# A second buffer for V's weights, placed in the output weights' room, with one V projection at every even step of the attention and loads in groups of four pieces

## The chip, the cores and the metric

The program runs on the 8 NeuronCores of one Trainium2 chip, each core on one sequence of the batch, with no exchange between them. The time of a run is that of its slowest core, in microseconds of the device. The kernel before takes 1385.93 us (median of 3 runs, 1385.89 to 1386.15). A step, below, is one tile of 128 queries of one head.

## The reference, cut to what matters

For each core's x of 2048 tokens x 2048 features, with 16 heads of 128:

```python
y = _layernorm(x)
q, k, v = (einsum('bsd,hed->bhse', y, W) for W in (W_Q, W_K, W_V))
pattern = softmax(where(causal, -1e9, (q @ k.T) / sqrt(128)))
x = x + einsum('bhse,hde->bsd', pattern @ v, W_O)
# second layer: layer norm, 8 experts of rank 64, each token takes its most probable one
h = einsum('nd,erd->ner', _layernorm(x), A)
x = x + (einsum('ner,eor->neo', h, B) / 64)[chosen expert] * its probability
```

## The kernel before

Three stages follow each other. The first (up to 109.7 us of the profile) normalizes 16 tiles of x, turns them by TensorE into `xnT`, which holds the whole normalized input in SBUF as bf16, and computes V of heads 0 and 1 and most of Q and K of head 0. The second (to about 1041 us) is the attention: 16 heads of 16 steps each, numbered 16*h + k. The third multiplies by the output weights and runs the experts. The change touches the second, and the places in memory that the first uses.

**TensorE's order in the attention** is written out by hand. At each step TensorE runs `scores` of one tile (one or two chunks of up to 1024 keys, into three PSUM buffers `sc` in turn), then the units that `units_at(h, k)` names, then at eight steps of a head a `pv` (the product with V for two tiles). In a head's order even k are the tiles of 8 and more (two chunks, `pbig`), odd k the small ones (`psmall`). Units are a `qk` (16 matmuls of 512 columns: a quarter of Q or K of the next head, at every odd k up to head 13) or a `v` (16 matmuls of 256 columns: one tile of V of the next pair of heads). Of the 16 v units of a pair the kernel before runs six in the even head, at k = 4, 6, ..., 14, and ten in the odd head, at k = 0, 1, ..., 8 and 10; so an even head has none at k = 0 and 2, an odd one none at 12 and 14, and at k = 1, 3, 5, 7 of an odd head a v unit and a qk unit stand together. Head 12 has no v unit; pair 7 (heads 14 and 15) is made in heads 13 and 14. The `pv` of pairs of tiles p = 7, 0, 6, 1, 5, 2 stand at steps 6, 7, 10, 11, 14, 15 of their head, p = 4 and 3 at steps 2 and 3 of the next one (18 and 19 in `PV_A`).

**PSUM** has two more buffers, `acc`, that all units and `pv` take in turn (`acc_banks`). `claim` makes TensorE wait until what the buffer last held has been copied out by ScalarE (`v_evac`, `qk_evac`, `z_evac`).

**The softmax** of a step goes from VectorE (`row_max`) to ScalarE (`exps`) to VectorE (`normalize`, which stands behind the row_max of the next step) to SyncE's queue, which turns the block by a DMA transpose into `pT` (`p_turn`). `scores` waits for the exponentials of the third chunk before it (`s_exp`, n - 2), `pv` for the transposes of its two tiles. ScalarE copies a lone v unit of a big tile's step ahead of that step's exponentials ("early"), and a `pv` of a big tile's step with no unit ahead of them too ("free"); all other copies come behind them.

**The weights** are loaded and cast from float32 to bf16 by GpSimd's queue in pieces of 128 KB, issued in a fixed order; at each step GpSimd first waits for the exponential of the step's first chunk (`at_step`). V's weights have one buffer of 8 pieces, `wvp`. So `load_v(pair, 0)` waits until all v units of the pair before are through (`v_mm`), five pieces follow in the last four steps of the odd head and three in steps 0 to 2 of the even head; the first v unit of the next pair, at step 4, waits for all eight (`wv_ld`). The pieces of K's and Q's weights stand at k = 3 to 6 (even head) or 0 to 3 (odd head) and 8 to 11, those of the output weights and of the experts' weights (96 in all) two a step at the steps left. Ahead of the attention GpSimd issues `load_qk(3, 0..3)`, whose first piece waits for unit 6 of head 0's Q and K, and then the eight pieces of pair 1.

In the first stage `xst` (48 KB) and `xnb` (12 KB, at offset 48 KB) lie in the room of the output weights (64 KB).

Of the kernel before, what the change touches and what calls it, by code (L numbers as in the profile page):

```python
# [7 lines left out]
BF16 = mybir.dt.bfloat16  # L8
# [26 lines left out]
QK_REST = ((0, 0), (0, 1), (0, 2), (0, 3), (1, 3), (1, 0), (1, 2), (1, 1))  # L35
P3 = (7, 6, 8, 9, 5, 4, 10, 11, 3, 2, 12, 13, 1, 0, 14, 15)
# [66 lines left out]
def units_at(h, k):  # L103
    units = []
    if h == 15:
        if k in (0, 1, 5, 7):
            units.append(("qk", 15, {0: 4, 1: 5, 5: 6, 7: 7}[k]))
        elif k == 2:
            units.append(("v", 7, 15))
        elif k in (8, 10, 12, 14):  # L110
            units.append(("o", 0, k // 2 - 4))
    elif h == 14:
        tiles = {4: 8, 5: 9, 6: 10, 8: 11, 10: 12, 12: 13, 14: 14}
        if k < 4:
            units.append(("qk", 15, k))
        elif k in tiles:
            units.append(("v", 7, tiles[k]))
    else:
        if h == 13 and k % 2 == 0:
            units.append(("v", 7, k // 2))  # L120
        elif h < 12 and h % 2 == 0 and k % 2 == 0 and k >= 4:
            units.append(("v", h // 2 + 1, k // 2 - 2))
        elif h < 12 and h % 2 == 1:
            tiles = {0: 6, 1: 7, 2: 8, 3: 9, 4: 10, 5: 11, 6: 12, 7: 13, 8: 14, 10: 15}
            if k in tiles:
                units.append(("v", (h + 1) // 2, tiles[k]))
        if k % 2:
            units.append(("qk", h + 1, k // 2))
    return units
# [25 lines left out]
def build_program():  # L155
# [17 lines left out]
    with es:  # L173
# [16 lines left out]
        wv_ld = sem("wv_ld")  # L190
# [160 lines left out]
        def _(pe):  # L351
# [8 lines left out]
            def v_unit(pair, tile):  # L360
                b = claim(("v", pair, tile))
                if tile == 0:
                    pe.wait_ge(wv_ld, 16 + 128 * pair)
                j, c = tile // 4, (tile % 4) * 128
                for dc in range(DC):
                    mm = pe.matmul(acc[b][:, 0:256], xnT[:, j, dc, c:c+128], wvp[:, dc, :],  # L366
                                   start=(dc == 0), stop=(dc == DC-1))
                mm.then_inc(v_mm, 1)
                freed[b] = (v_ev, 16 * pair + tile + 1)
# [51 lines left out]
            def out_proj(i, dmc):  # L421
# [15 lines left out]
                for h in range(NH):  # L437
                    z = zin[:, i // 2 % 2, h, c:c+128] if h < 15 else z15[:, p, c:c+128]
                    mm = pe.matmul(o_bank(i, dmc), z, woT[:, dmc, h, :], start=(h == 0), stop=(h == NH-1))  # L439
# [260 lines left out]
        def _(act):  # L700
# [7 lines left out]
            def v_evac(pair, tile):  # L708
                act.wait_ge(v_mm, 16 * pair + tile + 1)
# [84 lines left out]
        def _(pool):  # L794
# [35 lines left out]
            def load_v(pair, q):  # L830
                if pair and q == 0:
                    pool.wait_ge(v_mm, 16 * pair)
                pool.dma_start(out=wvp[:, 2*q:2*q+2].rearrange("p c e -> p (c e)"),
                               in_=wv_d[pair, :, 512*q:512*q+512]).then_inc(wv_ld, 16)

            def load_wo(i):
                if i >= 64:
                    c = (i - 64) // 2 * 512
# [3 lines left out]
                h, c = i // 4, i % 4  # L842
                pool.dma_start(out=woT[:, c, h, :], in_=wo_d[h*128:(h+1)*128, c*512:c*512+512]).then_inc(wo_ld, 16)
# [38 lines left out]
            pool.dma_start(out=wvp[:].rearrange("p c e -> p (c e)"), in_=wv_d[0]).then_inc(wv_ld, 16)  # L882
# [23 lines left out]
            for h in range(14):  # L906
                for k in range(16):
                    at_step(h, k)
                    if h % 2 == 0:
                        if h and h < 14 and k < 3:  # L910
                            load_v(h // 2 + 1, 5 + k)
                        elif 3 <= k < 7:
                            load_qk(2 * h + 4, k - 3)
                        elif 8 <= k < 12:
                            load_qk(2 * h + 5, k - 8)
                        elif pieces < 96:
                            load_wo(pieces)
                            pieces += 1
                            if pieces < 96:
                                load_wo(pieces)  # L920
                                pieces += 1
                    else:
                        if k < 4:
                            load_qk(2 * h + 4, k)
                        elif 8 <= k < 12:
                            load_qk(2 * h + 5, k - 8)
                        elif k >= 12 and h < 12:
                            if k == 12:
                                load_v((h + 3) // 2, 0)
                            load_v((h + 3) // 2, k - 11)  # L930
                        elif pieces < 96:
                            load_wo(pieces)
                            pieces += 1
                            if pieces < 96:
                                load_wo(pieces)
                                pieces += 1
# [172 lines left out]
```

## Time and profile before

| | us |
|---|---|
| median of the timed runs | 1385.93 |
| the profiled execution | 1380.91 |
| its span on the slowest core (7) | 1379.4 |
| spans of cores 0 to 6 | 1374.2, 1378.7, 1369.8, 1377.7, 1379.1, 1373.1, 1372.1 |
| start of head 0, 2, 8, 10, 12 on core 7 | 109.68, 232.86, 592.46, 711.13, 830.0 |

The granted clock of TensorE was 0.990 of full speed on core 7 (0.990 to 0.996 on the eight). A row of the timeline gives the start of a group of like instructions, the time from its first start to its last end, the engine, the line and the tiles, and in brackets how long the engine stood idle before it and what ended that. A unit's row overlaps the next one's start by some 0.2 us, as matmuls are pipelined.

### The profile page before, as it was taken

The numbers are of one execution on the slowest core, as the hardware profiler recorded it, in microseconds if no ns is written. First come the engines' busy times: TensorE is split into PE (matmuls) and PEld (weight loads), VectorE is DVE, ScalarE is ACT, GpSimd is POOL, SyncE is SP. The second block draws the span as 40 slices with busy tenths as digits, with TensorE's granted clock in tenths as the row PEclk, the third lists the DMA queues.
The fourth block names the chain that finished last, engine by engine and source line by source line (L and its number), as shares of the span: only waits on it lengthen the run. The fifth ranks groups of instructions, "written<-read, shape, count | busy, mean of one in ns | idle before, by whom it ended". The sixth has DMA issues, their size and how long they took to land.

```text
span 1379.4 us, 26133 instructions; the slowest of 8 cores (1369.8 to 1379.4 us)
## 1 busy us (share of the span) xinstructions
PE 1302.0 (94%) x8256; PEld 760.0 (55%) x8256; DVE 759.0 (55%) x1600; ACT 575.3 (42%) x1218; POOL 254.4 (18%) x523
## 2 busy tenths in 40 slices
PE   2897999999999999999999999999789999999998
PEld 2664665566566556656656664565444444444443
DVE  5744546545654655565465556655665444544445
ACT  2543545544554554555465555555543101101010
POOL 2213211121121111211111011000002123233122
PEclk9999999999999999999999999999999999999999
DMA  8909999999998998999898559863986988786853
GB/s 248 287 32 134 107 133 134 130 127 130 131 142 113 140 140 128 120 141 137 122 137 120 95 93 154 134 103 83 186 157 164 138 169 150 139 161 119 158 123 138
DMA packets 396148, 189.47 MB, mean 137 GB/s; under 512 B 329680, under 2 KB 379600, under 8 KB 393968
## 3 DMA queue, kind: packets, MB, share of 16 engines
q1 hardware_dynamic: 345920, 114.74, 49.7%
q0 software_dynamic: 50096, 73.07, 33.7%
q8 instruction: 71, 1.16, 0.4%
q14 instruction: 61, 0.50, 0.1%
HBM read 121.18 MB, written 28.84 MB: 109 GB/s over the span
## 4 chain that ended last, share of the span: by engine, by line
PE 80%; DMA 7%; DVE 4%; ACT 4%; issue 4%; SPq 1%; POOL 0%; DVEq 0%; ACTq 0%; POOLq 0%
PE acc L377 28%; PE sc L439 15%; PE acc L366 14%; PE sc L397 7%; PE acc L414 7%; PE sc L456 4%; DMA pT<-pbig 3%; ACT pbig L739 2%; DVE negm L571 2%; PE acc L476 2%; PE sc L476 2%; DMA xst<-x 2%; DMA wvp<-wv 1%; SPq L982 1%; DMA wqk<-wk 1%
## 5 line engine op out<-in xcount | busy, mean ns | idle before, releaser
L377 PE MATMUL acc<-xnT,wqk 128*128 128x512 bf16 x2048 | 468.8, 382 | 5.5 <-DMA wqk<-wk 3.2
L571 DVE TENSOR_REDUCE negm<-sc 128x1 f32<-128x1024 f32 (+7 forms) x256 | 241.7, 985 | 202.1 <-PE sc L397 187.3
L377 PEld LDWEIGHTS acc<-xnT,wqk 128*128 128x128 bf16 x2048 | 197.6, 99 | 229.2 <-issue 16.0
L739 ACT ACTIVATE pbig<-sc,nmx 128x1024 bf16<-128x1024 f32 (+7 forms) x256 | 235.3, 926 | 71.2 <-DVE nmx L574 70.5
L366 PE MATMUL acc<-wvp,xnT 128*128 128x256 bf16 x2048 | 248.4, 275 | 7.8 <-DMA wvp<-wv 7.7
L366 PEld LDWEIGHTS acc<-wvp,xnT 128*128 128x128 bf16 x2048 | 196.4, 99 | 39.1 <-issue 12.4
L439 PE MATMUL sc<-woT,zin 128*128 128x512 bf16 x900 | 204.0, 379 | 0.0
L397 PE MATMUL sc<-kT,qT 128*128 128x512 bf16 (+3 forms) x640 | 160.7, 348 | 17.8 <-ACT pbig L739 15.1
L414 PE MATMUL acc<-pT,vs 128*128 128x256 bf16 x1024 | 135.2, 276 | 13.7 <-DMA pT<-pbig 11.1
L439 PEld LDWEIGHTS sc<-woT,zin 128*128 128x128 bf16 x900 | 87.9, 98 | 105.3
L565 DVE TENSOR_REDUCE nmx<-sc 128x1 f32<-128x256 f32 (+7 forms) x128 | 96.6, 754 | 64.3 <-PE sc L401 64.1
L710 ACT ACTIVATE vs<-acc 128x256 bf16<-128x256 f32 x128 | 49.3, 385 | 186.3 <-PE acc L366 186.0
L414 PEld LDWEIGHTS acc<-pT,vs 128*128 128x128 bf16 x1024 | 99.8, 99 | 41.1 <-issue 16.3
L597 DVE TENSOR_TENSOR xt<-sc,xt 128x512 f32<-128x512 f32 x60 | 41.4, 691 | 129.9 <-PE sc L439 127.1
L739 ACT ACTIVATE psmall<-sc,nmx 128x256 bf16<-128x256 f32 (+7 forms) x128 | 95.2, 744 | 25.8 <-DVE nmx L565 17.7
L397 PEld LDWEIGHTS sc<-kT,qT 128*128 128x128 bf16 x640 | 56.4, 98 | 66.4 <-issue 31.6
L590 DVE TENSOR_SCALAR pbig<-pbig,rinv 128x1920 bf16<-128x1920 bf16 (+7 forms) x128 | 81.5, 637 | 14.0 <-DVE rinv L585 0.6
L747 ACT ACTIVATE gb<-xt,nmr,rstd 128x2048 bf16<-128x2048 f32 x16 | 33.5, 2097 | 132.9 <-POOL nmr L816 132.9
L720 ACT ACTIVATE kT<-acc 128x512 bf16<-128x512 f32 x64 | 38.3, 598 | 104.9 <-PE acc L377 104.9
L823 POOL DMA_DIRECT2D wqk<-wq x60 | 31.9, 532 | 233.1 <-ACT pbig L739 180.1
L583 DVE TENSOR_TENSOR ssum<-sums 128x1 f32<-128x1 f32 x128 | 20.2, 158 | 92.0 <-ACT pbig L739 91.0
L823 POOL DMA_DIRECT2D wqk<-wk x56 | 29.6, 529 | 197.2 <-ACT pbig L739 166.7
(81 smaller groups left out, 1109.6 us busy)
## 6 DMA issues: line engine op xcount, KB each, us to landing
xst<-x SPq DMA_DIRECT2D x15, 1024.0 KB, 17.7
out<-xt POOLq DMA_DIRECT2D x60, 256.0 KB, 3.6
xt<-x POOLq DMA_DIRECT2D x52, 256.0 KB, 11.9
woT<-wo POOLq DMA_DIRECT2D x64, 128.0 KB, 6.2
wqk<-wq POOLq DMA_DIRECT2D x60, 128.0 KB, 4.0
zd<-zs SPq DMA_DIRECT2D x120, 64.0 KB, 3.3
wvp<-wv POOLq DMA_DIRECT2D x56, 128.0 KB, 4.9
wqk<-wk POOLq DMA_DIRECT2D x56, 128.0 KB, 3.9
```

What stands on the lines that cost most here:

```text
L366: mm = pe.matmul(acc[b][:, 0:256], xnT[:, j, dc, c:c+128], wvp[:, dc, :], start=(dc == 0), stop=(dc == DC-1))
L377: mm = pe.matmul(acc[b][:, 0:512], wqk[:, n % 3, dc, :], xnT[:, j, dc, :], start=(dc == 0), stop=(dc == DC-1))
L397: mm = pe.matmul(sc[n % 3][:, o:o+k1-k0], qT[h % 2][:, tile*128:(tile+1)*128], kT[h % 2][:, k0:k1], start=True, stop=(k1 < keys))
L414: pe.matmul(acc[b][:, 0:256], vs[(h // 2) % 2][:, blk, e0:e0+128], blocks[:, blk, :], start=(blk == 0), stop=False)
L439: mm = pe.matmul(o_bank(i, dmc), z, woT[:, dmc, h, :], start=(h == 0), stop=(h == NH-1))
L456: mm = pe.matmul(h_bank, gT[:, i % 2, dc, :], faT[:, dc, :], start=(dc == 0), stop=(dc == DC-1))
L476: mm = pe.matmul(y_bank[dmc], hmT[:, i % 2, q, :], fbB[:, q, dmc*512:(dmc+1)*512], start=(q == 0), stop=(q == 3))
L565: dve.tensor_reduce(nmx[:, r:r+1], sc[n % 3][:, 0:keys], axis=AX.X, op=ALU.max, negate=True).then_inc(s_max, 1)
L571: then_own(dve.tensor_reduce(negm[:, r, c:c+1], sc[n % 3][:, 0:min(1024, keys - 1024 * c)], axis=AX.X, op=ALU.max, negate=True))
L590: dve.tensor_scalar(rows, rows, rinv[:, q:q+1], None, op0=ALU.mult).then_inc(s_nrm, 1)
L739: act.activation(p_rows(seq)[:, 1024*c:1024*c+w], sc[n % 3][:, 0:w], AF.Exp, bias=nmx[:, seq % 4:seq % 4 + 1], accum_out=sums[:, seq % 4, ...
L823: pool.dma_start(out=wqk[:, n % 3, 4*q:4*q+4].rearrange("p c e -> p (c e)"), in_=src[n // 2, :, 512*q:512*q+512]).then_inc(wqk_ld[n % 3], 16)
```

## The change

V's weights get a second buffer: `wvp[0]` lies in the last 8 KB of the output weights' room, `wvp[1]` where the one buffer was; pair n uses `wvp[n % 2]`. The output weights are laid out head by head, so that the last 8 KB are those of heads 14 and 15; these eight pieces are loaded last, in head 12, behind a wait for pair 6's v units. `xnb` moves to the room of the probabilities. Each of heads 0 to 11 runs one v unit at each even k, in the order `V_SEQ`, which begins with tiles 10 and 11, because V's buffer still serves the last `pv` of the head before in steps 2 and 3; `pv` now waits for all 16 tiles of a pair (pairs 1 to 6). Pair n+2's weights are loaded during the heads that make pair n+1. GpSimd's order in every head is four pieces of K at k = 0 to 3, four of V at 4 to 7, four of Q at 8 to 11, and two a step of the output weights' list at 12 to 15.

```diff
+V_SEQ = (10, 11, 0, 1, 2, 3, 4, 5, 6, 7, 8, 9, 12, 13, 14, 15)
+def v_index(pair, tile):
+    return V_SEQ.index(tile) if 1 <= pair <= 6 else tile
+def v_need(pair, last):
+    return 16 * pair + (16 if 1 <= pair <= 6 else last + 1)
...
-        elif h < 12 and h % 2 == 0 and k % 2 == 0 and k >= 4:
-            units.append(("v", h // 2 + 1, k // 2 - 2))
-        elif h < 12 and h % 2 == 1:
-            tiles = {0: 6, 1: 7, 2: 8, 3: 9, 4: 10, 5: 11, 6: 12, 7: 13, 8: 14, 10: 15}
-            if k in tiles:
-                units.append(("v", (h + 1) // 2, tiles[k]))
+        elif h < 12 and k % 2 == 0:
+            units.append(("v", h // 2 + 1, V_SEQ[8 * (h % 2) + k // 2]))
...
-        woT = put("woT", [128, NJ, NH, 512], BF16, at_wo)
+        woT = put("woT", [128, NH, D], BF16, at_wo)
-        xnb = put("xnb", [128, 3, D], BF16, at_wo + 48 * KB)
+        xnb = put("xnb", [128, 3, D], BF16, at_p)
-        wvp = put("wvp", [128, DC, 256], BF16, at_w + 12 * KB)
+        wvp = [put(f"wvp{i}", [128, DC, 256], BF16, at) for i, at in enumerate((at_wo + 56 * KB, at_w + 12 * KB))]
...
-                if tile == 0:
-                    pe.wait_ge(wv_ld, 16 + 128 * pair)
+                if v_index(pair, tile) == 0:
+                    pe.wait_ge(wv_ld[pair % 2], 16 + 128 * (pair // 2) if pair % 2 == 0 else 128 * (pair // 2 + 1))
...
-                pe.wait_ge(v_ev, 16 * (h // 2) + 2 * p + 2)
+                pe.wait_ge(v_ev, v_need(h // 2, 2 * p + 1))
...
-                if pair and q == 0:
-                    pool.wait_ge(v_mm, 16 * pair)
+                if pair >= 2 and q == 0:
+                    pool.wait_ge(v_mm, 16 * (pair - 1))
...
-                if i >= 64:
-                    c = (i - 64) // 2 * 512
+                if 56 <= i < 88:
+                    c = (i - 56) // 2 * 512
...
+                if i == 88:
+                    pool.wait_ge(v_mm, 112)
+                piece = i if i < 56 else i - 32
...
+                    if k < 4:
+                        load_qk(2 * h + 4, k)
+                    elif k < 8:
+                        if h < 12:
+                            load_v(h // 2 + 2, 4 * (h % 2) + k - 4)
+                    elif k < 12:
+                        load_qk(2 * h + 5, k - 8)
+                    elif pieces < 88 or (h >= 12 and pieces < 96):
+                        load_wo(pieces)
+                        load_wo(pieces + 1)
+                        pieces += 2
```

The 21 lines of the old order of loads that the last block replaces are in the function printed above.

## Rows read from the trace of the kernel before

**Rows 1.** The page: busy time of the engines; windows: span, busy time by engine, clock, DMA.
```profile
PE 1302.0 (94%) x8256; PEld 760.0 (55%) x8256; DVE 759.0 (55%) x1600; ACT 575.3 (42%) x1218; POOL 254.4 (18%) x523
...
588.80:646.00 57.20, 54.45 (x353) 33.02 (x352) 33.32 (x73) 31.32 (x74) 10.19 (x19) 1.00 0.97 138
646.00:707.50 61.50, 61.11 (x417) 39.44 (x416) 32.62 (x71) 30.86 (x72) 12.13 (x23) 1.00 0.87 126
```

**Rows 2.** TensorE's waits, whole span: for whom, us in total, times, longest.
```profile
PE sc L397 <- ACT pbig L739: 15.1, 21, 2.3
PE acc L414 <- DMA pT<-pbig: 11.1, 8, 4.4
PE acc L366 <- DMA wvp<-wv: 7.7, 4, 2.2
...
PE acc L377 <- ACT zs L727: 2.4, 6, 0.4
```

**Rows 3.** Timeline of TensorE, core 7, places in heads 2, 4, 8, 9, 12 and 15.
```profile
248.16 3.15 PE L366 MATMUL acc<-wvp,xnT 128*128 128x256 bf16 x16 [2.16 <-DMA wvp<-wv]
...
361.29 2.08 PE L414 MATMUL acc<-pT,vs 128*128 128x256 bf16 x9 [1.19 <-DMA pT<-pbig]
...
598.38 0.54 PE L397 MATMUL sc<-kT,qT 128*128 128x512 bf16 x2 [0.51 <-ACT pbig L739]
...
663.76 3.61 PE L377 MATMUL acc<-xnT,wqk 128*128 128x512 bf16 x16 [0.39 <-ACT zs L727]
...
861.24 1.58 PE L414 MATMUL acc<-pT,vs 128*128 128x256 bf16 x13 [1.53 <-DMA pT<-pbig]
...
1028.12 1.36 PE L414 MATMUL acc<-pT,vs 128*128 128x256 bf16 x11 [1.44 <-DMA pT<-pbig]
```

**Rows 4.** The same for core 4, step 2 of head 12.
```profile
838.09 2.03 PE L414 MATMUL acc<-pT,vs 128*128 128x256 bf16 x9 [1.83 <-DMA pT<-pbig]
```

**Rows 5.** Timeline of TensorE, core 7, head 0 from its first scores to step 7.
```profile
110.54 0.22 PE L401 MATMUL sc<-maskU,idb 128*128 128x128 bf16 x1
...
115.54 0.54 PE L397 MATMUL sc<-kT,qT 128*128 128x512 bf16 x2 [0.51 <-ACT pbig L739]
...
120.63 0.59 PE L397 MATMUL sc<-kT,qT 128*128 128x512 bf16 x2 [0.78 <-ACT pbig L739]
121.62 0.48 PE L397 MATMUL sc<-kT,qT 128*128 128x512 bf16 x2 [0.40 <-ACT pbig L739]
...
122.31 1.91 PE L366 MATMUL acc<-wvp,xnT 128*128 128x256 bf16 x16
124.05 0.38 PE L397 MATMUL sc<-kT,qT 128*128 128x512 bf16 x1
...
134.88 3.36 PE L414 MATMUL acc<-pT,vs 128*128 128x256 bf16 x15 [4.44 <-DMA pT<-pbig]
...
138.57 4.04 PE L377 MATMUL acc<-xnT,wqk 128*128 128x512 bf16 x16
142.44 0.27 PE L414 MATMUL acc<-pT,vs 128*128 128x256 bf16 x1
```

**Rows 6.** Timeline of GpSimd, core 7: the issues around the start of head 0.
```profile
105.68 2.21 POOL L823 DMA_DIRECT2D wqk<-wq  x4 [19.30 <-PE acc L377]
107.86 4.25 POOL L833 DMA_DIRECT2D wvp<-wv  x8
```

**Rows 7.** Tile wvp on core 7: the last two issues of pair 1, and their landing.
```profile
L833 POOL DMA_DIRECT2D wvp<-wv x2: 610/614/618, 111.0 to 111.5; - x2
...
DMA to landing us min/median/max: 9.0/9.8/10.7
```

**Rows 8.** Tile wvp on core 5: all eight issues of pair 1, and their landing.
```profile
L833 POOL DMA_DIRECT2D wvp<-wv x8: 557/590/618, 106.1 to 109.7; - x8
...
DMA to landing us min/median/max: 4.9/6.4/8.0
```

**Rows 9.** The page: DMA issues, median us from issue to landing.
```profile
pT<-pbig SPq DMA_TRANSPOSE x128, 5.8
```

More of the change, by code:

```diff
@@ L189, in build_program @@
         wqk_ld = [sem(f"wqk_ld{i}") for i in range(3)]
-        wv_ld = sem("wv_ld")
+        wv_ld = [sem(f"wv_ld{i}") for i in range(2)]
         wo_ld = sem("wo_ld")
@@ L438, in out_proj @@
                     z = zin[:, i // 2 % 2, h, c:c+128] if h < 15 else z15[:, p, c:c+128]
-                    mm = pe.matmul(o_bank(i, dmc), z, woT[:, dmc, h, :], start=(h == 0), stop=(h == NH-1))
+                    mm = pe.matmul(o_bank(i, dmc), z, woT[:, h, dmc*512:(dmc+1)*512], start=(h == 0), stop=(h == NH-1))
                 mm.then_inc(o_mm, 1)
@@ L708, in v_evac @@
             def v_evac(pair, tile):
-                act.wait_ge(v_mm, 16 * pair + tile + 1)
+                act.wait_ge(v_mm, 16 * pair + v_index(pair, tile) + 1)
                 act.activation(vs[pair % 2][:, tile, :], acc[bank_of[("v", pair, tile)]][:, 0:256],
@@ L830, in load_v @@
             def load_v(pair, q):
-                if pair and q == 0:
-                    pool.wait_ge(v_mm, 16 * pair)
-                pool.dma_start(out=wvp[:, 2*q:2*q+2].rearrange("p c e -> p (c e)"),
-                               in_=wv_d[pair, :, 512*q:512*q+512]).then_inc(wv_ld, 16)
+                if pair >= 2 and q == 0:
+                    pool.wait_ge(v_mm, 16 * (pair - 1))
+                pool.dma_start(out=wvp[pair % 2][:, 2*q:2*q+2].rearrange("p c e -> p (c e)"),
+                               in_=wv_d[pair, :, 512*q:512*q+512]).then_inc(wv_ld[pair % 2], 16)
             def load_wo(i):
-                if i >= 64:
-                    c = (i - 64) // 2 * 512
+                if 56 <= i < 88:
+                    c = (i - 56) // 2 * 512
                     dst, src = (fbb_d, fb_d) if i % 2 else (fab_d, fa_d)
@@ L841, in load_wo @@
                     return
-                h, c = i // 4, i % 4
-                pool.dma_start(out=woT[:, c, h, :], in_=wo_d[h*128:(h+1)*128, c*512:c*512+512]).then_inc(wo_ld, 16)
+                if i == 88:
+                    pool.wait_ge(v_mm, 112)
+                piece = i if i < 56 else i - 32
+                h, c = piece // 4, piece % 4
+                pool.dma_start(out=woT[:, h, c*512:c*512+512], in_=wo_d[h*128:(h+1)*128, c*512:c*512+512]).then_inc(wo_ld, 16)
             def load_z(j, q):
@@ L881, in _ @@
             pool.wait_ge(x_q[2], 16)
-            pool.dma_start(out=wvp[:].rearrange("p c e -> p (c e)"), in_=wv_d[0]).then_inc(wv_ld, 16)
+            pool.dma_start(out=wvp[0][:].rearrange("p c e -> p (c e)"), in_=wv_d[0]).then_inc(wv_ld[0], 16)
             for e in range(NE):
@@ L908, in _ @@
                     at_step(h, k)
[L909 to L936, printed above, removed]
+                    if k < 4:
[9 more added lines that the diff above has]
+                        pieces += 2
             g_scale(0)
```

4 lines of the change are left out of this document (2 added, 2 removed).

## The prediction

> **What bounds the kernel now.** I read the busy times first: TensorE is busy for 94% of the span, no other engine for more than 55%. The windows of one even and one odd head (heads 8 and 9) say the same of the attention: TensorE works 54.45 of 57.20 us and 61.11 of 61.50 us [rows 1]. So the even head has 2.75 us of idle TensorE, the odd head 0.39, and VectorE and ScalarE are at some 33 and 31 us in both, far from binding. Only what TensorE waits for can be won, as its work stays the same: 128 units of V, 128 of Q and K, the same scores and products.
>
> Then I read TensorE's waits [rows 2]: exponentials 15.1 us, the transposed probabilities 11.1 us, V's weights 7.7 us, a copy of z 2.4 us. The timeline says where they lie [rows 3, 5], and they repeat with the pattern of units. In heads 2, 4, 6, 8 and 10 there is a wait of about 0.51 us for an exponential at step 2, where no v unit stands between two large scores (the row at 598.38 is one of five). At the first v unit of a pair, step 4 of the even head, TensorE waits up to 2.2 us for weights that could be fetched only once the one buffer was free (row at 248.16, one of four on this core). Late in an odd head and at step 2 of the next, where v units are missing, the product with V waits for its transpose (1.19 us at 361.29, 1.83 us on core 4 [rows 4]). At step 3 of an odd head the qk unit, directly behind a v unit, waits 0.39 us for the copy of z (row at 663.76, one of six). The clock adds to it: after a wait the granted clock is at its lower level for a stretch, 1.2 instead of 2.4 GHz, so a v unit took 3.15 us instead of 1.91 and nine matmuls 2.08 us, where thirteen take 1.58 at full clock [rows 3, 5].
>
> **The change part by part, on core 7.** *V's weights.* From pair 2 on the eight pieces are issued during the two heads before the one that needs them, into a buffer free since the end of the pair before last, so the added waits on `v_mm` are met when GpSimd comes to them. The last piece is issued some 9 steps, over 30 us, ahead of its use; the slowest landing seen is 10.7 us [rows 7]. The wait of 7.7 us goes [rows 2].
>
> *V units at every even step.* An even head gets two more units (k = 0 and 2), an odd head two fewer; both then have the spacing of an even head's steps 4 to 15. A unit holds TensorE for 1.74 us (122.31 to 124.05 in rows 5). The scores at step 2 come 1.74 us later than before, against a wait of 0.51: that goes, five times, 2.5 us. The product with V at step 2 of an even head gets three units more ahead of it (steps 14, 0 and 2), 5.2 us of cover for waits of at most 1.83 us; the one at step 14 of an odd head gets those of steps 12 and 14, 3.5 us. So of the 11.1 us of waits for large transposes I take off all but three: 4.44 at the start (below), 1.53 in head 12 and 1.44 in head 15, where no unit is added [rows 2, 3, 5]. That leaves 3.7 us removed. No v unit stands ahead of a qk unit in the same step any more: 2.4 us. Two places at the low clock go with their waits: 3.15 - 1.91 = 1.2 us, and 2.08 - 9/13 x 1.58 = 1.0 us, together 2.2. Sum removed: 7.7 + 2.5 + 3.7 + 2.4 + 2.2 = 18.5 us.
>
> What is late next? With the v unit at step 2, the second product (step 3) claims the buffer of the first, which ScalarE copies only behind step 2's two exponentials, as that copy is no longer put ahead. TensorE gives this some 6.3 us (unit, product, qk unit), the row maxima and exponentials need about 5.5 by the pattern at steps 6 and 10 of even heads, which show no such wait. I take 0; were it late by the 0.39 us of today's wait, it would cost 0.39 x 12 = 4.7 us.
>
> *Loads.* A head now issues 20 pieces in some 57.8 us where the busiest head before issued 21 in 57.2. Two output-weight pieces a step in steps 12 to 15 beside v units is what even heads do today. Moving K's pieces to k = 0 to 3 meets no wait (the unit that frees their buffer ran in step 15 of the head before). GpSimd's queue holds nothing else in the attention, and SyncE's order is unchanged. The large transposes land 5.8 us after issue [rows 9], and all `pv` now have the cover that those of even heads have today. The last eight output-weight pieces land in head 12, three heads ahead of their use. The other place of `xnb`, the layout of `woT` and the wait for all 16 tiles of V (met a head earlier) cost 0.
>
> *The start of head 0.* This is the price. The first v unit of pair 1 moves from step 4 to step 0, but its weights don't come earlier: GpSimd issues them behind the wait for unit 6 of head 0, from 107.86 to 112.1 [rows 6], and the last landed 10.7 us after 111.5, at 122.2 [rows 7]. TensorE's v unit at step 4 began at 122.31, so it was just in time. Now TensorE is ready for that unit at about 110.6, when the first scores end [rows 5], and waits 11.7 us. Nothing else moves then: scores of step 1 are queued behind it, VectorE's normalize behind their maximum, ScalarE's exponentials behind the copy of this very unit ("early"), GpSimd's next loads behind those exponentials, SyncE's transposes behind the normalize. In return what was waiting before is done by the time it is needed: 0.51 + 0.78 + 0.40 of waits for exponentials, 4.44 for the transpose, and the low clock after it, (3.36 - 15/13 x 1.58) + (4.04 - 3.61) = 2.0 us [rows 3, 5], 8.1 in all. The long wait brings its own low clock; I take 1.5 us, near the 1.2 of one v unit above. Stringing the durations together from 122.3 (three big scores 0.9, 0.9 and 0.8, four qk units of 3.45, four v units, one product, 1.5 for the clock) brings the end of step 7's qk unit to about 149.6, which with the two added v units taken off (3.5) is 146.1 against 142.44 [rows 5]: +3.7 us; the list of waits would say 11.7 + 1.5 - 8.1 = 5.1. I take +4. Bounds: if the weights land as soon as on the best core, 8.0 us after the last issue [rows 8], the wait is 9.0 and the price +1; if the transpose is late by its 4.4 us again and the clock costs 3.4, it is +10.
>
> The DMA page of the Trainium skill (DMA: Bandwidth & Descriptors, Anatomy of one DMA) fits a GpSimd-issued transfer by about 2.0 us plus bytes over 436 GB/s. By it the last piece would land some 3 us after 112.1, the wait at step 0 would be about 4 us, and this step would be a gain of about 4. The rows disagree, with 8.0 to 10.7 us after issue for pieces queued behind eleven others on all eight cores at once [rows 7, 8], and they decide.
>
> *Sum.* 18.5 - 4 = 14.5 us less. The profiled execution of 1380.91 becomes 1366.4. The timed median stands 5.0 us above the profiled execution; I keep that distance: 1385.93 - 14.5 = 1371.4. The other cores near 1379 us have the same pattern, and those that start with a shorter transposition wait are up to 10 us faster already.
>
> **Rivals.** *A: the cover is not enough.* V's weights stop being waited for, but with TensorE faster the transposes and exponentials are late again by as much as now. For it: the DMA engines are 87 to 97% busy in the two windows [rows 1]. Against it: even heads' later steps have this very density and no regular wait. Removed then: 7.7 + 2.4 + 1.2, less the price at its upper end of 10: about 1 us, or 7 with the price I take. Time 1379 to 1385.
>
> *B: slower, by the transposes of steps 12 and 14.* The eight output-weight pieces stand in steps 12 to 15 of every head, ahead of the product at step 2, whose cover in odd heads shrinks by the unit at step 1. If the pieces delay a transpose by as much as those of the start did, 4.44 us [rows 5] against a margin of about 3, it costs 1.4 us and, with the low clock, 2.6 a head, in 11 heads 29 us: 1400. It decides the sign from 14.5 / 11 = 1.3 us a head. Against it: even heads do the same today, and the following odd head's step 2 shows no wait.
>
> *C: TensorE, with fewer gaps, is granted less clock.* If the mean clock on core 7 fell from 0.990 by 0.01, 1302 us of busy TensorE [rows 1] would grow by 13 and the gain be gone: 1384. Against it: in the windows the odd head with 99% busy TensorE has a clock of 1.00. The page TensorE: Matmul & The Clock Gate of the Trainium skill (Part 1, the limiter's warning) says that a die with three cores of dense matmuls falls to 13/16 of the clock; eight cores at 0.990 do not bear it out here.
>
> *D: the start is everything.* The two pipelines that feed step 0 to 7 recover more slowly than I string together, at the upper price of 10 while all else goes as forecast: 8.5 us less, 1377.4.
>
> **Chances.** Forecast (1366 to 1375) 0.68, D 0.12, A 0.10, B 0.06, C 0.04. Up to +10 at the start, and 20 us removed instead of 18.5, give the range 1365 to 1380. A measurement of this kernel tells 0.2%, 2.8 us, from no change: faster 0.87 (forecast, D, most of A), within it 0.06 (the rest of A, part of C), slower 0.07.
>
> **What would show it.** In the profile after: a first v unit of head 0 with a wait of 9 to 12 us for V's weights, and no other wait for them; no wait for an exponential at step 2 of heads 2 to 10, none of the copy of z at step 3; two heads of the middle taking some 115.5 us where two took 118.7 [rows 1]; `pv` waits for transposes only in heads 12 and 15. Regular `pv` waits at step 2 would show B or A, a clock under 0.98 in the middle C. The forecast falls if the middle gains less than 10 us or the start costs more than 10.

## The result and the profile after

The changed kernel takes 1368.04 us (median of 9 runs) where the kernel before takes 1387.86 (median of 10, with the first three of 1385.93 among them): 0.9862 of its time, 95% interval 0.9838 to 0.9887, so 1.1 to 1.6% faster. The profiled execution took 1365.77 us, its slowest core, now core 6, 1364.2, against 1380.91 and 1379.4 before. So the traces differ by 15.1 us, the medians by 19.8. In some executions of these kernels the four cores of one die show a lower granted clock, down to 0.811, and the time is longer (one of the ten before, 1605.31 us): the ratios and the times of the experiments below leave these out.

TensorE's waits over the whole span of the kernel after (for whom, us in total, times, longest), the answer to [rows 2]:

```profile
PE sc L492 <- ACT xnb L710: 27.9, 11, 13.5
PE sc L402 <- ACT pbig L744: 11.3, 12, 2.6
PE acc L371 <- DMA wvp<-wv: 11.3, 1, 11.3
PE acc L419 <- DMA pT<-pbig: 3.4, 3, 2.1
```

The four waits for V's weights have become a single one, of 11.3 us. The waits for large transposes have fallen from 11.1 us in 8 places to 3.4 in 3, those for exponentials from 15.1 in 21 to 11.3 in 12, and the line for the copy of z is gone. The windows of heads 8 and 9 (span, busy TensorE, weight load, VectorE, ScalarE, GpSimd, clock, DMA), to be held against [rows 1]:

```profile
580.30:637.70 57.40, 57.03 (x380) 36.23 (x386) 33.33 (x72) 31.20 (x73) 10.44 (x21) 1.00 1.04 130
637.70:695.10 57.40, 57.03 (x379) 36.30 (x385) 33.32 (x72) 31.30 (x73) 10.45 (x21) 1.00 0.93 133
```

Both heads now take 57.40 us with TensorE busy for 57.03, where they took 57.20 and 61.50 with 2.75 and 0.39 idle. Every head from 1 to 11 takes 57.4 us on all eight cores, measured between the starts of the first scores. Head 0 is the exception (timelines of TensorE and of GpSimd, core 6):

```profile
109.91 0.22 PE L406 MATMUL sc<-maskU,idb 128*128 128x128 bf16 x1
121.43 3.57 PE L371 MATMUL acc<-wvp,xnT 128*128 128x256 bf16 x16 [11.31 <-DMA wvp<-wv]
...
143.67 1.80 PE L419 MATMUL acc<-pT,vs 128*128 128x256 bf16 x15
```

```profile
107.23 4.25 POOL L838 DMA_DIRECT2D wvp<-wv  x8
127.18 0.54 POOL L828 DMA_DIRECT2D wqk<-wk  x1 [15.70 <-ACT pbig L744]
```

The weights are issued at the old time, and everything stands until they have landed: GpSimd's next load comes 15.7 us later, because it waits for an exponential that waits for this very unit. What the wait does to the clock is seen in windows of core 6 (columns as above; the last three are the granted clock, DMA share and GB/s, and a clock of 1.00 is 2.4 GHz):

```profile
110.00:113.00 3.00, 0.12 (x2) 0.00 (x0) 2.25 (x3) 0.00 (x0) 1.48 (x3) 0.79 1.10 99
113.00:117.00 4.00, 0.00 (x0) 0.00 (x0) 0.00 (x0) 0.00 (x0) 0.00 (x0) 0.50 1.01 123
...
121.00:125.00 4.00, 3.57 (x17) 2.49 (x18) 0.00 (x0) 0.00 (x0) 0.00 (x0) 0.50 0.00 0
125.00:129.00 4.00, 3.85 (x20) 1.90 (x19) 1.44 (x4) 3.07 (x8) 0.86 (x2) 0.95 0.11 7
```

The idle TensorE is at its lower level (0.50, 1.2 GHz), the whole first v unit runs at it, 3.57 us instead of 1.91, and the clock is back to 2.4 GHz some time after 125 us. In return the product with V of step 6 starts at 143.67 with no wait, where it waited 4.44 us before [rows 5].

Core 7 before was one of three cores with so long a wait there. Core 0 before:

```profile
132.96 1.80 PE L414 MATMUL acc<-pT,vs 128*128 128x256 bf16 x15 [1.83 <-DMA pT<-pbig]
```

On cores 3, 4 and 7 this wait was 4.4 to 5.4 us and head 0 took 61.7 to 62.1 us; on the other five it was 0.3 to 1.8 us and head 0 took 55.1 to 56.6. Now head 0 takes 66.4 to 71.4 us, with two v units (3.5 us) more. So each core against itself pays 1.1 to 12.2 us there, 7.4 in the mean of the eight.

### The profile page after: what moved, and what is told of

It reads as the page before. It is cut to its first block, busy times and chain, and to the rows that moved or that the text cites. A ratio compares the mean times of both kernels' runs of the same rounds, so it can differ in the third digit from the quotient of the medians.

```text
span 1364.2 us, 25988 instructions; the slowest of 8 cores (1354.2 to 1364.2 us)
## 1 busy us (share of the span) xinstructions
PE 1285.8 (94%) x8111; PEld 759.8 (56%) x8256; DVE 760.1 (56%) x1600; ACT 575.0 (42%) x1218; POOL 252.2 (18%) x523
## 3 DMA queue, kind: packets, MB, share of 16 engines
q1 hardware_dynamic: 345920, 114.74, 47.6%
## 4 chain that ended last, share of the span: by engine, by line
PE 85%; DMA 6%; DVE 3%; issue 3%; ACT 2%; POOL 1%; SPq 0%; DVEq 0%; ACTq 0%; POOLq 0%
PE acc L382 31%; PE acc L371 15%; PE sc L444 13%; PE sc L402 8%; PE acc L419 8%; PE sc L461 4%; PE acc L481 2%; PE sc L481 2%; DMA gT<-gb 2%; DMA xst<-x 2%; DVE negm L576 1%; DMA pT<-pbig 1%; ACT pbig L744 1%; PE sc L406 1%; DMA wqk<-wk 1%
## 5 line engine op out<-in xcount | busy, mean ns | idle before, releaser
L382 PE MATMUL acc<-xnT,wqk 128*128 128x512 bf16 x1967 | 459.0, 381 | 7.7 <-DMA wqk<-wk 3.4
L371 PE MATMUL acc<-wvp,xnT 128*128 128x256 bf16 x2048 | 246.9, 274 | 11.4 <-DMA wvp<-wv 11.3
L402 PE MATMUL sc<-kT,qT 128*128 128x512 bf16 (+2 forms) x608 | 155.9, 347 | 15.2 <-ACT pbig L744 11.3
L744 ACT ACTIVATE psmall<-sc,nmx 128x256 bf16<-128x256 f32 (+7 forms) x128 | 95.0, 743 | 23.1 <-DVE nmx L570 22.1
L723 ACT ACTIVATE qT<-acc 128x512 bf16<-128x512 f32 x64 | 38.2, 597 | 73.8 <-PE acc L382 73.8
## 6 DMA issues: line engine op xcount, KB each, us to landing
xt<-x POOLq DMA_DIRECT2D x52, 256.0 KB, 11.3
```

Source lines behind the costliest of these rows:

```text
L382: mm = pe.matmul(acc[b][:, 0:512], wqk[:, n % 3, dc, :], xnT[:, j, dc, :], start=(dc == 0), stop=(dc == DC-1))
L402: mm = pe.matmul(sc[n % 3][:, o:o+k1-k0], qT[h % 2][:, tile*128:(tile+1)*128], kT[h % 2][:, k0:k1], start=True, stop=(k1 < keys))
L744: act.activation(p_rows(seq)[:, 1024*c:1024*c+w], sc[n % 3][:, 0:w], AF.Exp, bias=nmx[:, seq % 4:seq % 4 + 1], accum_out=sums[:, seq % 4, ...
```

## The experiments

All ratios are to the kernel before on the same chip, with the 95% interval.

| run | V's buffers | v units | loads | ratio |
|---|---|---|---|---|
| the change | two | even spacing | regular | 0.9862 (0.9838 to 0.9887) |
| v1_first | two | even spacing | regular, pair 1 early | 0.9747 (0.9730 to 0.9764) |
| tail13 | two | even spacing | as v1_first, none of the output weights in head 12 | 0.9752 (0.9728 to 0.9777) |
| new_units_old_loads | two | even spacing | old places | 0.9871 (0.9826 to 0.9916) |
| swap_q_wo | two | even spacing | output weights at 8 to 11 | 0.9866 (0.9846 to 0.9886) |
| burst_wo | two | even spacing | output weights all at 14 | 0.9914 (0.9865 to 0.9963) |
| swap_loads | two | even spacing | output weights at 4 to 7, V at 12 to 15 | 0.9993 (0.9973 to 1.0012) |
| buffer_tail | two | old | old places, none of the output weights in head 12 | 0.9923 (0.9897 to 0.9950) |
| buffer_only | two | old | old places | 0.9959 (0.9941 to 0.9976) |
| old_units | two | old | regular | 1.0027 (0.9994 to 1.0060) |
| one_buffer | one | even spacing | V's eight pieces at 14 | 1.0341 (1.0317 to 1.0366) |

### The price of the start: v1_first

```diff
-            for q in range(4):
-                load_qk(3, q)
             for q in range(8):
                 load_v(1, q)
+            for q in range(4):
+                load_qk(3, q)
```

> The changed kernel, with one swap ahead of the attention: GpSimd issues the eight pieces of V's weights of pair 1 before the four pieces that wait for unit 6 of head 0's Q and K, so some 20 us earlier (from about 86 us instead of 108). My theory (the start of head 0 is the price of the change, 11.3 us of idle TensorE and one v unit at the low clock): the wait at step 0 is gone, head 0 takes 57.4 us like the others instead of 66 to 69, and the time is 10 to 13 us under the changed kernel, ratio to the kernel before near 0.977. Rival (the idle time at step 0 only pays in advance what the exponentials and the transpose of head 0's first steps cost anyway, as they did before the change): the waits come back at steps 2, 4 and 6, head 0 takes 62 us or more, and the gain is 5 us or less.

Measured: 1354.05 us, 1.15% of the time of before under the change (0.9862 - 0.9747), some 16 us, or 14.0 between the medians, where 10 to 13 had been expected. GpSimd issues the weights as soon as the last normalization is done, and the v unit follows the first scores at once (GpSimd, then TensorE, core 2, the slowest):

```profile
85.39 4.32 POOL L838 DMA_DIRECT2D wvp<-wv  x8 [0.16 <-issue]
```

```profile
109.39 0.22 PE L406 MATMUL sc<-maskU,idb 128*128 128x128 bf16 x1
109.45 1.91 PE L371 MATMUL acc<-wvp,xnT 128*128 128x256 bf16 x16
```

Head 0 takes 55.8 us on all eight cores, against 66.4 to 71.4 in the changed kernel. The early waits don't come back, so the rival falls: with the even spacing, head 0's exponentials and transposes are in time by themselves. This version is faster than both kernels.

### The buffer without the spacing: old_units, buffer_only, buffer_tail

The units of the kernel before, with the second buffer. old_units keeps the new order of loads:

```diff
-        elif h < 12 and k % 2 == 0:
-            units.append(("v", h // 2 + 1, V_SEQ[8 * (h % 2) + k // 2]))
+        elif h < 12 and h % 2 == 0 and k % 2 == 0 and k >= 4:
+            units.append(("v", h // 2 + 1, k // 2 - 2))
+        elif h < 12 and h % 2 == 1:
+            tiles = {0: 6, 1: 7, 2: 8, 3: 9, 4: 10, 5: 11, 6: 12, 7: 13, 8: 14, 10: 15}
+            if k in tiles:
+                units.append(("v", (h + 1) // 2, tiles[k]))
```

> The second buffer and the new loads alone: the v units stand where they stood before the change (six in the even head from step 4, ten in the odd head). My theory (buffer and spacing each remove their own waits): no wait for V's weights, but the waits of step 2 (exponential), step 3 of odd heads (copy of z) and of pv for transposes stay. Two middle heads take 118.7 - 2.3 = 116.4 us, against 114.8 with the new units, so 9 to 10 us of the gain for the buffer and 9 to 12 us for the spacing, less the price of the start, which is absent here: time 9 to 11 us under the kernel before. Rival (the weights' wait only moves: pv waits for transposes and exponentials take it up): two middle heads stay at 118 us or more and the time is within 3 us of the kernel before.

A miss: 1390.39 us, ratio 1.0027, where 9 to 11 us less had been expected. The wait for V's weights is gone from heads 2 to 10, but at step 2 of these heads the product with V now waits longer than the weights ever made it wait (timeline of core 5, step 2 of head 4; before, 1.19 us stood at this place, [rows 3]):

```profile
357.74 2.08 PE L423 MATMUL acc<-pT,vs 128*128 128x256 bf16 x9 [3.22 <-DMA pT<-pbig]
```

Two things had changed at once: TensorE comes to that product earlier, and eight output-weight pieces instead of V's five now stand at steps 12 to 15 ahead of it. buffer_only gives the loads their old places back:

```diff
+                        elif k >= 12 and h < 10:
+                            if k == 12:
+                                load_v((h + 5) // 2, 0)
+                            load_v((h + 5) // 2, k - 11)
```

> The second buffer with the v units and the order of loads of the kernel before: V's pieces stand at the same steps (12 to 15 of odd heads, 0 to 2 of even ones) but for one pair later, pair 2's in head 0 at steps 0, 1, 2 and 7 in place of output-weight pieces. It asks why the second buffer with the new loads and old units gained nothing (1.0027 of the kernel before, with waits of 2 to 4 us of pv for its transpose at step 2 of even heads). Theory now (the eight output-weight pieces at steps 12 to 15 of odd heads delayed the transpose of step 14 while no v unit covered it): with V's five pieces there as before, these waits are back at 0.2 to 1.8 us, the weights' wait is gone, time 8 to 11 us under the kernel before (ratio 0.992 to 0.994). Rival (without the wait for V's weights TensorE comes to that pv earlier in any case, and it waits there instead): waits of 2 us and more at step 2 or 14 here too, and a ratio within 0.997 to 1.003.

Measured 1383.39 us, ratio 0.9959: between the two expectations. Heads 2 to 10 did get shorter (an even head takes 55.3 us at best, where it took 56.7 before), but head 12 took 49.2 to 56.3 us instead of 46.7 to 49.4. Eight output-weight pieces had slid into it, four of them at its first steps, and head 12 has no v units to cover a late transpose (GpSimd and TensorE, core 1):

```profile
828.28 2.22 POOL L855 DMA_DIRECT2D woT<-wo  x4 [17.13 <-ACT pbig L748]
```

```profile
845.38 3.36 PE L423 MATMUL acc<-pT,vs 128*128 128x256 bf16 x15 [4.30 <-DMA pT<-pbig]
```

buffer_tail moves these pieces on to head 13 and changes nothing else:

```diff
-                        elif pieces < 88 or (h >= 12 and pieces < 96):
+                        elif pieces < 88 or (h >= 13 and pieces < 96):
```

> The second buffer alone (old units, old places of the loads), as in the run buffer_only, but with the last eight output-weight pieces in head 13 instead of head 12. That run gained 0.4% where 0.6 to 0.8% had been expected; its even heads 2 to 10 were 1.7 us shorter or more, but its head 12 took 49 to 58 us against 47 to 50 before. Theory (the buffer by itself is worth the weights' wait, 9 to 10 us, and the pieces that it pushed into head 12 took half of it back): head 12 at 47 to 48 us, ratio 0.991 to 0.994. Rival (the wait moves to the transposes in all heads): head 12 changes nothing, 0.995 to 0.997.

Measured 1376.44 us, ratio 0.9923, head 12 at 46.7 to 47.6 us. So the buffer alone is worth 0.8%, about 10.7 us, if the loads that it displaces go where there is cover, 0.4% if they land in head 12, and nothing if they stand in front of the transposes of an uncovered step.

One cost is still in these two ratios. Head 0, which took at most 62.1 us before, took 64.1 to 65.6 us on five cores of buffer_only and 64.8 to 65.2 on four of buffer_tail, with waits of up to 8.2 us for the transpose at step 6 (here core 6 of buffer_only):

```profile
139.56 3.36 PE L423 MATMUL acc<-pT,vs 128*128 128x256 bf16 x15 [8.16 <-DMA pT<-pbig]
```

Both runs load pieces of pair 2 in head 0 where the kernel before loads output weights. That this is the cause was not tried, nor was this pattern with pair 1's weights issued early, so 0.8% need not be all that the buffer alone can give.

### The spacing without the regular loads: new_units_old_loads

The edit is the loads' part of buffer_only on the changed kernel.

> The second buffer and the new v units, with the order of loads of the kernel before (V's pieces one pair ahead, as in the run with the old units; in this one GpSimd's first V piece at step 12 has to wait until the unit of step 14, so five pieces come close together). Theory (the even spacing covers the transposes whatever the order of loads, the regular pattern itself brings nothing as long as each piece comes early enough): heads 1 to 11 take 57.4 us, time within 3 us of the changed kernel, ratio 0.984 to 0.988. Rival (the regular pattern carries a part of the gain): waits of pv for transposes at steps 6, 10 or 14 behind the output-weight pieces of steps 4 to 7 and behind the bunched V pieces, heads 58 to 60 us and a ratio over 0.990.

Measured 1371.09 us, ratio 0.9871. On seven cores heads 1, 2, 4 and 6 to 11 take 57.4 to 57.6 us, on core 5 head 1 takes 58.9 and head 3 60.9; heads 3 and 5 elsewhere take up to 59.3, and head 12 takes 51.8 to 55.9 us where the change has 46.8 to 47.4, for the reason just seen. The expectation held for the time, and for the heads but for heads 3 and 5: from head 1 to 11 the even spacing carries the gain, not the order of loads. What the regular order gives is a head 12 without output-weight pieces at its first twelve steps, and heads 3 and 5 without their small waits.

### Where the output weights may stand: swap_loads, swap_q_wo, burst_wo, tail13

```diff
-                    elif k < 8:
+                    elif 8 <= k < 12:
+                        load_qk(2 * h + 5, k - 8)
+                    elif k >= 12:
                         if h < 12:
-                            load_v(h // 2 + 2, 4 * (h % 2) + k - 4)
-                    elif k < 12:
-                        load_qk(2 * h + 5, k - 8)
+                            load_v(h // 2 + 2, 4 * (h % 2) + k - 12)
```

> The changed kernel with two groups of loads exchanged: output weights (two pieces a step) at steps 4 to 7, V's weights (one a step) at steps 12 to 15. My theory (the place of the loads is free as long as the products with V have the cover of the even spacing): heads 1 to 11 stay at 57.4 us and the time is within 2 us of the changed kernel. Rival (the pattern of loads matters for the transposes): waits of pv for transposes appear at steps 10, 11 or 2 and heads become 0.3 us or more longer, 3 us in all.

A miss for both: 1388.39 us, ratio 0.9993. The whole gain is gone, but not by the rival's mechanism (waits of core 1):

```profile
PE acc L371 <- DMA wvp<-wv: 21.7, 6, 11.0
PE acc L419 <- DMA pT<-pbig: 14.3, 6, 6.2
```

My edit left the last piece of V's weights one step of lead: heads 2, 4, 6, 8 and 10 wait for it at step 0, 1.63 to 3.64 us each on this core, 10.7 us beside the 11.0 of the start; these heads took 59.0 to 64.0 us over the cores. And the output-weight pieces at steps 4 to 7 also stood in head 12, where two products with V waited 6.21 and 3.96 us on this core; head 12 took 52.2 to 60.8 us over the cores. In heads 1 to 11 the products waited 0.3 to 1.0 us at three places.

swap_q_wo avoids the first error: output weights at steps 8 to 11, Q's pieces at 12 to 15, half a head before their use.

```diff
-                    elif k < 12:
-                        load_qk(2 * h + 5, k - 8)
+                    elif k >= 12:
+                        load_qk(2 * h + 5, k - 12)
```

> The changed kernel with the output-weight pieces at steps 8 to 11 (two a step) and Q's pieces at 12 to 15, which are needed only at step 9 of the next head. The earlier exchange put V's last pieces one step ahead of their use and so cost 1.6 to 3.6 us a pair, and output-weight pieces at steps 4 to 7 delayed the transposes of head 12, which has no v units. Theory (only the lead of a piece and missing cover cost time, not the place of the output-weight pieces): heads 1 to 11 at 57.4 us, time within 3 us of the changed kernel, ratio 0.984 to 0.989, with a wait of 1 to 4 us more in head 12. Rival (pieces of the output weights are only harmless at steps 12 to 15): waits of pv at steps 14 and 15 in the heads with v units, 0.3 us or more a head.

Measured 1370.77 us, ratio 0.9866, as the change; most heads from 1 to 11 take 57.4 us (single ones up to 61.7 on core 1, by a wait of 2.85 us at step 14), and head 12 51.4 to 55.3, 4 to 8 us more than in the change where 1 to 4 had been expected.

burst_wo issues all eight pieces of a head at step 14:

```diff
-                    elif pieces < 88 or (h >= 12 and pieces < 96):
-                        load_wo(pieces)
-                        load_wo(pieces + 1)
-                        pieces += 2
+                    elif k == 14 and (pieces < 88 or (h >= 12 and pieces < 96)):
+                        for piece in range(pieces, pieces + 8):
+                            load_wo(piece)
+                        pieces += 8
```

> The changed kernel with all eight output-weight pieces of a head issued at step 14, one behind the other, instead of two a step at steps 12 to 15: the strongest form of rival B, pieces queued in front of the transpose of step 14 that the product at step 2 waits for. Theory (cover of about 16 us against 11 to 12 that the chain needs, so 3 to 4 us of delay are free): the eight pieces take some 6 to 8 us of the queues, the transpose is late by up to 4 us over its usual landing, and pv at step 2 waits 0 to 2 us in some heads: ratio 0.986 to 0.997. Rival B: it waits 4 us in each head, with the low clock 6: ratio 1.02 or more. If nothing is waited for at all, the ratio is that of the changed kernel.

Measured 1378.07 us, ratio 0.9914 with a wide interval, within the expected range. Most heads still take 57.4 us; on core 5 two of them wait at step 2:

```profile
193.21 2.08 PE L419 MATMUL acc<-pT,vs 128*128 128x256 bf16 x9 [6.39 <-DMA pT<-pbig]
```

The second waits 3.56 us, where 0 to 2 had been expected; the two heads took 65.7 and 63.9 us. So rival B of the prediction is a real mechanism, with an idle time of up to 6.4 us a place, but beside v units it needs the burst: two pieces a step stay inside the cover. The Trainium skill (DMA: Bandwidth & Descriptors, Issuing engines are not separate DMA queues) says that transfers started by different engines run on the same 16 DMA engines and interleave; this run agrees: the burst on GpSimd's queue goes with these waits for SyncE's transposes, up to 6.39 us.

tail13 is v1_first with the last eight output-weight pieces in head 13, one a step:

```diff
+                        elif h == 13:
+                            load_wo(88 + k - 4)
...
+                    elif h == 13:
+                        load_wo(92 + k - 12)
-                    elif pieces < 88 or (h >= 12 and pieces < 96):
+                    elif pieces < 88:
```

> The changed kernel with pair 1's weights issued first (as in the run v1_first, ratio 0.9747) and the last eight output-weight pieces, which stood at steps 12 to 15 of head 12, moved to head 13, one a step at steps 4 to 7 and 12 to 15. Head 12 has no v units, so its transposes have little cover: the waits of pv at step 2 of head 13 were 0.4 to 4.2 us with the pieces in head 12. Theory (pieces cost where cover is missing): these waits go, 1 to 3 us, ratio 0.9725 to 0.9745. Rival (the waits around head 12 are those of the missing units, not of the loads): no change, 0.9747 and the same waits.

Head 13 takes 57.4 us on all cores, with no wait at step 2, against 57.4 to 64.1 in v1_first. But the time is 1352.33 us, ratio 0.9752: no difference from v1_first that could be told, where 1 to 3 us had been expected. In v1_first's trace the core that ended last, core 2, had no such wait (its head 13 took 57.4 us), and head 12 still takes up to 50.1 us, by waits such as 1.77 us at its step 6 on core 4.

### The new units with one buffer: one_buffer

V's eight pieces are issued at step 14 of the odd head, behind the pair's last v unit.

```diff
+                    if h % 2 and h < 12 and k == 14:
+                        for q in range(8):
+                            load_v(h // 2 + 2, q)
```

> The new v units at every even step, but with one buffer for V's weights: the eight pieces are issued at step 14 of the odd head, behind that pair's last v unit. My theory (the even spacing needs the buffer): TensorE waits at step 0 of heads 2, 4, 6, 8 and 10 for about 5 us each (issue 4.4 us, landing 5 to 8, less 6.7 us of work in between) and loses about 1.5 us more at the low clock, 25 to 35 us in all over the changed kernel, so 5 to 15 us slower than the kernel before. Rival (the spacing alone brings the gain, the weights are early enough in any case): waits under 2 us each, time at or under the kernel before.

Measured 1437.86 us, ratio 1.0341: the sign of the theory, but some 47 us slower than before where 5 to 15 had been expected, and 66 over the change where 25 to 35 had been. TensorE's waits and GpSimd's timeline on core 5:

```profile
PE acc L371 <- DMA wvp<-wv: 76.2, 6, 14.6
```

```profile
233.79 4.24 POOL L838 DMA_DIRECT2D wvp<-wv  x8
...
253.46 0.53 POOL L828 DMA_DIRECT2D wqk<-wk  x1 [14.36 <-ACT pbig L744]
```

The last v unit of that pair is over at about 230.3 us, but GpSimd issues from 233.8, as it first waits for the exponential of step 14 and issues two other pieces; the last piece then lands 10.2 us after its issue. The five waits of heads 2 to 10 are 10.7 to 14.6 us, not 5. With one buffer filled at this place the even spacing loses more than it brings; no other place was tried.

### Single places of the old pattern: unit2_at3, unit0_at1

```diff
-        elif h < 12 and k % 2 == 0:
+        elif h < 12 and (k == 3 or (k % 2 == 0 and k != 2)):
```

> The changed kernel with the v unit of step 2 moved to step 3 in heads 0 to 11, so that it stands directly ahead of a qk unit. It asks for the price of one place of the old pattern. Theory (the qk unit then waits for the copy of z, 0.39 us idle, and each such wait costs 0.15 us more than its idle time, for the pipeline that runs empty): step 3 and with it each head 0.5 us longer, heads at 57.9 us, 5 to 7 us in all. Rival (the unit of step 2 also covers the exponentials of step 2 and the transpose): waits for exponentials at step 2 or of pv at step 2 as well, heads 58.5 us or more.

```diff
-        elif h < 12 and k % 2 == 0:
+        elif h < 12 and (k == 1 or (k % 2 == 0 and k)):
```

> The changed kernel with the v unit of step 0 moved to step 1 in heads 0 to 11, ahead of that step's qk unit. Theory (the spacing of the big tiles decides: from the scores of step 0 to those of step 2 TensorE has the same work between as in the changed kernel, the copy of z at step 1 is of no product, so nothing waits): heads at 57.4 to 57.7 us, time within 3 us of the changed kernel. In head 0 the wait for V's weights shrinks by the scores of step 1 alone. Rival (the place of a unit beside a qk unit costs by itself, as in odd heads before): 0.4 us or more a head, 4 to 6 us in all.

Each has one execution that can be compared, the profiled one (1366.85 and 1365.46 us), so they are read by their heads and steps. With the unit at step 1 heads 1 to 11 take 57.4 us, as expected. With the unit at step 3 they take 57.4 us too, but for four single heads of 57.5 to 58.6 on three cores, and that is a miss: steps 2 and 3 take 1.91 and 6.13 us (core 3) instead of 3.65 and 4.38 (core 4 of the change), the same sum, with no wait for the copy of z. So a v unit beside a qk unit costs nothing by itself. What differs from the old odd heads is that step 2 there also held a v unit, which by the rule of the code put the copy of z behind the exponentials of step 2, while a step without a unit has it ahead of them. That this order was the cause of the 0.39 us was not tried alone.

## Why the prediction was right, and where its sizes were not

The forecast was 1371.4 us and 14.5 less than before; measured are 1368.04 and, by the ratio, 19.2 less (15.7 to 22.5). The direction and the range held, and the named waits went; several sizes were off and partly cancelled. Its steps:

- **What bounds the kernel.** Right: TensorE's work is unchanged, its idle time in the middle is gone, and VectorE and ScalarE still work 33 and 31 us of a head of 57.4.
- **V's weights, spacing: 18.5 us removed.** The kinds of wait were right, their sum too small. On core 7 heads 1 to 11 took 658.6 us before, 655.1 without the two v units that they then had more; now they take 631.7 on every core: 23.4 us less (22.1 to 27.5 over the cores). Step by step against the new heads (of core 4), the old even heads' step 4 was 9.5 us too long in all (forecast 7.7 and 1.2 for the clock), their steps 1 to 3 9.3 us (forecast 2.5 for the exponentials, and most of 3.7 and 1.0 for transposes and clock), step 3 of the odd heads 3.4 us (forecast 2.4), other steps 1.2. The mis-sized term is that I took the idle column as the price of a wait. A row's end lies some 0.16 us behind the start of the next group when TensorE runs on without a break, and that overlap is lost too. Step 4 of head 8, before (core 7) and now (core 4):

```profile
605.04 0.22 PE L401 MATMUL sc<-maskU,idb 128*128 128x128 bf16 x1
607.38 1.91 PE L366 MATMUL acc<-wvp,xnT 128*128 128x256 bf16 x16 [2.12 <-DMA wvp<-wv]
...
590.69 0.22 PE L406 MATMUL sc<-maskU,idb 128*128 128x128 bf16 x1
590.75 1.91 PE L371 MATMUL acc<-wvp,xnT 128*128 128x256 bf16 x16
```

The step took 4.84 us with an idle time of 2.12, and takes 2.56 now, 2.28 less. Where the clock fell it added more: step 4 of head 2 lost 3.52 us for 2.16 idle, step 2 of head 4 lost 2.95 for 1.70. Step 1 of even heads was 0.28 us longer without a row that shows any wait. At the 18 waits of heads 1 to 11 the 0.16 us make some 2.9, an estimate, and step 1 makes 1.4: together 4.3 of the 4.9 us that the forecast missed here.

- **What is late next: nothing.** Right; there is no wait for a copy of z.
- **Loads cost nothing.** Right for the change itself and for heads 1 to 11. But I argued it by the density of pieces in covered heads. The runs show that the cover decides: the same pieces went with up to 9 us more in head 12 (56.3 us in buffer_only, 47.2 on that core in buffer_tail), and it matters that the new order leaves the first twelve steps of head 12 with only K's and Q's pieces, which I had not weighed.
- **The start of head 0.** The wait was 11.3 us (11.7 forecast; 8.7 to 12.9 over the cores), the last piece landed 10.4 us after issue (10.7 before), and head 0 took 69.2 us where core 7 took 61.7 with two v units fewer: 69.2 - 61.7 - 3.5 = 4.0, as forecast. But of the 8.1 us of old waits that the forecast took back, the 4.44 and the clock behind it stood on three cores only. It set the others aside as up to 10 us faster already, while core 1, with the short wait, was at 1378.7 us. Core against core the price was 1.1 to 4.3 us on those three and 9.3 to 12.2 on the other five. That the number fits the slowest cores is in part luck. v1_first shows the other side of it: the place was a loss of 13.4 us against what the new order could do (69.2 - 55.8), and only 4.0 net because core 7 had lost 9.4 there itself. By the fit of the Trainium skill (DMA: Bandwidth & Descriptors, Anatomy of one DMA), which is for one transfer, this step would have been a gain of about 4 us, an estimate; the trace disagrees for pieces queued behind others, with 7.4 to 10.4 us from issue to landing.
- **Sum.** In the traces of the slowest cores: 0.6 us earlier at head 0's start, +4.0, -23.4, and 4.9 us more from head 12 to the end (549.4 us on core 7 before, 554.3 on core 6 now, with waits of 2.5 us for a transpose of the experts' stage and 2.09 for one in head 15), together -15.1, the difference of the spans. Those 4.9 us were not forecast; on the other cores this part took 548.5 to 551.7 us. So 14.5 came near 15.1 because 4.9 us too little in the middle met 4.9 us too much at the end. In the mean of the eight cores it is -0.2, +7.4, -24.6 and +1.6: 15.9 us less.
- **The distance of trace and median.** I kept 5.0 us. It was 2.3 after (1368.04 - 1365.77), and before it was 7.0 against the median of ten. The profiled execution of before lies under all ten of its timed runs (1381.39 and more). The step that fails is the use of one execution for the price of waits that vary: the ten runs show that this one was short. Why the others were longer, no trace shows.
- **Rivals.** A's condition was met only by old_units. B needs bursts where v units stand, or steps without them (old_units). C: the clock was 0.989 on core 6 and 1.00 in the middle heads with TensorE busy for 99%, so neither C nor the limiter of the Trainium skill's page TensorE: Matmul & The Clock Gate (Part 1), which would take a die with three such cores to 13/16, is seen in these traces; the 0.811 named in the section on the result is near that level. D's price came on four of the eight cores (10.1 to 12.2 us), but not as the difference of the slowest ones (+4.0), nor did its time: the middle gave more.

## What to carry to other kernels

Where one engine is the bound and a chain of other engines feeds it, filler work at even distances can be worth as much as the buffer that allows it (0.9% between buffer_only and new_units_old_loads, 0.4 to 0.8% for the buffer), and the order of the loads then matters mostly where no filler stands (here head 12) and where a piece has a short lead. For each consumer that is moved ahead, ask whether its producer moved too: the best single edit of this case was to issue eight loads 22 us earlier. Price a wait by the length of its step with and without it, on every core and in several executions, not by its idle time on one.

## What the runs showed of the hardware

After an idle time of 11.3 us TensorE's first 16 matmuls took 3.57 us instead of 1.91. A wait of 2.12 us cost 2.28 us (step 4 of head 8 before), and one of 2.16 us cost 3.52 (step 4 of head 2), with the v unit behind it at 3.15 us instead of 1.91. Eight cast loads of 128 KB issued in a row landed 7.4 to 10.4 us after issue on core 6, where the median of all of V's pieces in the changed kernel is 3.7 us. Eight loads of GpSimd in a burst made a product with V wait up to 6.4 us for a transpose of SyncE.
